# A two-layer graph network on one core: where each scatter waits for its table, and where node tile 23 is updated

## The chip, the core and the metric

The kernel runs on one NeuronCore of a Trainium2 chip. Its engines have queues of their own and meet only through semaphores: TensorE (PE, matrix products), VectorE (DVE), ScalarE (ACT), GpSimd (POOL), SyncE (SP, which here only issues transfers), and 16 DMA engines that all queues share. The metric is the device time of one launch in microseconds (us). Three runs of the kernel before took 2617.3, 2610.91 and 2610.54 us, median 2610.91.

## The reference, cut to what matters

There are 3125 nodes with 160 features and 100000 edges, sorted by `dst`. Two layers follow each other, each with a residual and a layer norm:

```python
x = layernorm(x + L0(x, node_vec1, edge_attr_4, edge_attr_8, ..., src, dst))
x = layernorm(x + L1(x, edge_attr_3, edge_attr_64, ..., src, dst))

# L0: an MLP with two gelus gives the edge weights; features are gathered by src
h = gelu(gelu(edge_scalar_attr @ Wfc1 / 8**.5) @ Wfc2 / 8);  w = h @ Wfc3 / 8
gs, gv = f_s[src], f_v[src]             # f = linear maps of x, scaled by node_vec1
mid = (products of w, gs, gv and edge_attr_4)
n = segment_sum(mid, dst) / 32**.5      # sum over the edges that END in a node
out = skip(x) + alpha(n) * (n @ Wl2)

# L1: the edge MLP has one relu; features are gathered by dst, summed by src
w = relu(edge_feature @ W_fc1) @ W_fc2
xs, xv = s[dst], v[dst]
tp = (products of w, xs, xv and the direction edge_attr / |edge_attr|)
agg = segment_sum(tp, src) / 32         # sum over the edges that START in a node
out = gated(agg @ W_out + skip(x))
```

All arithmetic is in float32.

## The kernel before, in words

**Units.** 128 edges are a tile, four tiles a group, two tiles a pair. Padded there are 784 tiles, 196 groups (`NGRP`) and 392 pairs (`NPAIR`). The nodes are 25 tiles of 128 (`NT`), numbered 0 to 24.

**First layer** (`fast()` on each engine, 196 groups and `SUM_LAG` = 2 steps to drain, numbered 0 to 197 and all written out). POOL gathers the rows of the source nodes with four indirect transfers for each group (L626). PE runs the MLP (`layer1`, `layer2`, `layer3`), DVE multiplies weights and gathered rows (`products`, L1404 and L1409, which waits for the gather), PE sums the products of a group per node (`tile_sums`, L865), ACT copies that out (L759), PE spreads it to a window of nodes (`window_sums`, L874 to L880), and DVE adds the window to the accumulators `acc_a` and `acc_b` (`add_window`, L1417). Because `dst` is sorted, a node tile is complete once enough groups are added. Then PE multiplies its accumulators by the output weights (`update`, L949 to L953), DVE forms the residual and the statistics (`updated`, L1365 to L1371), DVE finds the root by three Newton steps and normalises (`normalised`, L1376 to L1384), PE transposes the rows (`turn`), ACT copies them (`turned`), PE projects them for the second layer (`project`), ACT copies the results (`skipped`, `rows_out`, `crosses`), and SP stores the node tile's rows (`store_feat`, L427). `tile_at` places these steps for tiles 0 to 22 (`LOOPED`) between the groups. Tiles 23 and 24 come behind the last step: PE issues `update(23)`, `update(24)`, then `turn` and `project` of 23 and of 24; DVE issues `updated(23)`, `normalised(23)`, `updated(24)`, `normalised(24)`. `update(23)` needs 194 groups added, `update(24)` all 196. Tile 23 uses the PSUM bank `ps_nd`, tile 24 a part of `ps_w`. All engines then meet at the semaphore `joined`, and the second layer's first windows are loaded when all stored rows have landed.

**Second layer** (`second_layer`, 392 pairs and two steps to drain). PE gathers through one-hot matrices and computes the edge MLP and the messages (L1118, L1084, L1094, L1096), DVE multiplies (L1565) and finishes them (L1572, L1576), PE adds up messages of the same source node within a tile (L1105), ACT copies these sums to `summed` (L839), DVE works out the row indices `sidx` (L1583, L1586), and POOL scatters the sums with two indirect transfers that add into rows in HBM (L644).

**The four partial tables.** A transfer that adds must not meet another one in the same table. So pair `u` adds its tiles to tables 0 and 1 when `u` is even, to tables 2 and 3 when it is odd, and a table's next scatter waits until its last one has landed (`tab_in`, 16 for each). In `scatter` POOL waits for both of the pair's tables, then for `sidx`, and then issues both transfers. `settled` is a wait followed by an increment of the counter `passed`, which nobody waits for. POOL's loop has four pairs in a round, after four that are written out. `summed` and `sidx` have four buffers: ACT may write `summed` of pair `u` once both scatters of pair `u - 4` have landed.

**Behind the second layer** SP loads the four tables in five chunks (L568, each waits for its table's last scatter), PE and DVE add them, and gate, residual and norm follow (L1161 to L1697, L846, L851).

Of the kernel before, what the change touches and what calls it, by code (L numbers as in the profile page):

```python
# [31 lines left out]
NT = -(-N // P)  # L32
# [42 lines left out]
def since(eng, sem, count):  # L75

    if not isinstance(count, int) or count > 0:
        eng.wait_ge(sem, count)


def settled(eng, sem, count, passed):


    since(eng, sem, count)
    if not isinstance(count, int):
        eng.sem_inc(passed, 1)
# [33 lines left out]
def groups_before(u):  # L120

    return min(8 * (u + 1) + 2, NGRP)


def tile_at(s, lag, tiles=LOOPED):

    u, rest = divmod(s - lag - 5, 8)
    return u - 1 if rest == 0 and u - 1 in tiles else None
# [12 lines left out]
def gnn_kernel(nc, t, out):  # L141
    top = ExitStack()
    with top:
# [58 lines left out]
        with ExitStack() as cs:  # L202
# [381 lines left out]
            def _(pool):  # L584
# [52 lines left out]

                def scatter(u, j, r):
                    into = [(r * 2 + k) % NTAB for k in range(2)]
                    for k in range(2):  # L640
                        since(pool, tab_in[into[k]], 16 * (j * 2 + r // 2))
                    settled(pool, sidx_done, u + 1, passed)
                    for k in range(2):
                        pool.indirect_dma_start(  # L644
                            out=t["tabs"][into[k]],
                            out_offset=bass.IndirectOffsetOnAxis(ap=sidx[:, r, k:k + 1], axis=0),
                            in_=summed[:, r, k, 0:OW], in_offset=None, compute_op=ALU.add,
                        ).then_inc(tab_in[into[k]], 16)
# [236 lines left out]
            def _(pe):  # L885
# [53 lines left out]
                def update(u, bank, groups):  # L939

                    pe.wait_ge(acc_done, groups)
                    pe.wait_ge(r_ok, 6)
                    if u in OWN:
                        pe.wait_ge(res_ready, own_count(u) + 1)
                    if bank is ps_nd:
                        since(pe, y_done, u)
                    here = slice(u * P, u * P + P)
                    to_s, to_v = bank[:, 0:65], bank[:, 65:161]
                    pe.matmul(to_s, acc_a[:, 0, here], r_s[:, 0, :], start=True, stop=False)  # L949
                    pe.matmul(to_s, acc_b[:, 0, here], r_s[:, 1, :], start=False, stop=True)  # L950
                    pe.matmul(to_v, acc_b[:, 0, here], r_v[:, 0, :], start=True, stop=False)
                    for c in range(3):
                        last = pe.matmul(to_v, acc_a[:, c, here], r_v[:, 1 + c, :], start=False, stop=c == 2)  # L953
                    last.then_inc(r_ready, 1)
# [14 lines left out]
                def fast():  # L969
                    def step(s, j, r):  # L970
                        if runs(s, NGRP):
                            layer1(s, r, j)
                        v, _, vr = lagged(s, j, r, 1, 2)
                        if runs(v, NGRP):
                            layer3(v, vr)
                        u, _, ur = lagged(s, j, r, SUM_LAG, 2)
                        if runs(u, NGRP):
                            pe.wait_ge(g1_done, min(s + 1, NGRP))
                            since(pe, part_done, u)
                            pe.wait_ge(sel_ready, u + 1)  # L980
                            pe.wait_ge(prod_done, u + 1)
                            tile_sums(pe, ur, part_ready)
                        if runs(s, NGRP):
                            layer2(s, r)
                        if runs(u, NGRP):
                            pe.wait_ge(part_done, u + 1)
                            pe.wait_ge(place_ready, u + 1)
                            since(pe, acc_done, u)
                            window_sums(pe, parts[:, ur, :], place[:, u % 4, :, :], ur, agg_done)
                        v = tile_at(s, -2, OWN)  # L990
                        if v is not None:
                            pe.wait_ge(y_done, v)
                            own_term(v, v - OWN[0] + 1)
                        v = tile_at(s, 0)
                        if v is not None:
                            update(v, ps_nd, groups_before(v))
                        v = tile_at(s, 3)
                        if v is not None:
                            turn(v, ps_nd, tr_done)
                        v = tile_at(s, 4)  # L1000
                        if v is not None:
                            project(v, ps_nd, xt2_done, y_ready)
                    split_steps(pe, NGRP, SUM_LAG, step, head=NGRP)
                    for v in range(LOOPED[-1] + 1, NT):
                        update(v, node_bank(v), groups_before(v))
                    for v in range(LOOPED[-1] + 1, NT):
                        turn(v, node_bank(v), tr_done)
                        project(v, node_bank(v), xt2_done, y_ready)

# [177 lines left out]
            def _(dve):  # L1187
# [233 lines left out]
                def fast():  # L1421
                    def step(s, j, r):
                        if runs(s, NGRP):
                            since(dve, part_ready, s - 1)
                            select(s, r % 2, pad_off[:, bass.ds(s * G, G)], s + 1)
                            since(dve, agg_done, s - 3)
                            positions(r, slot_rel[:, bass.ds(s, 1)])
                        u, _, ur = lagged(s, j, r, SUM_LAG, 4)
                        if runs(u, NGRP):
                            base = dve.value_load(base_i[0:1, bass.ds(u, 1)], min_val=0, max_val=N)  # L1430
                            dve.wait_ge(agg_done, u + 1)
                            since(dve, acc_done, u)
                            add_window(ur % 2, base)
                        if runs(s, NGRP):
                            products(s, j, r)
                        if isinstance(s, int) and s == ROWS_FROM:
                            row_squares()
                        if isinstance(s, int) and s == ROWS_FROM + 1:
                            row_sums()
                        if isinstance(s, int) and s == ROWS_FROM + 2:  # L1440
                            row_last()
                        if isinstance(s, int) and s == ROWS_ROOT + 1:
                            row_inverse()
                        if isinstance(s, int) and s == ROWS_ROOT + 2:
                            row_newton()
                        if isinstance(s, int) and s == ROWS_ROOT + 3:
                            row_factor()
                        if isinstance(s, int) and s == ROWS_ROOT + 4:
                            row_dirs()
                        if s == RO_AT:  # L1450
                            clear_out()
                        if s == SH_FROM:
                            sh_squares()
                        if s == SH_FROM + 1:
                            sh_sums()
                        if s == SH_FROM + 2:
                            sh_last()
                        if s == SH_ROOT + 1:
                            sh_inverse()
                        if s == SH_ROOT + 2:  # L1460
                            sh_newton()
                        if s == SH_ROOT + 3:
                            sh_factor()
                        if s == SH_ROOT + 4:
                            sh_dirs()
                        v = tile_at(s, -2, OWN)
                        if v is not None:
                            own_part(v)
                        v = tile_at(s, 0)
                        if v is not None:  # L1470
                            updated(v, ps_nd)
                        v = tile_at(s, 1)
                        if v is not None:
                            normalised(v)
                    chained[0] = 0
                    split_steps(dve, NGRP, SUM_LAG, step, 4, head=NGRP)
                    for v in range(LOOPED[-1] + 1, NT):
                        updated(v, node_bank(v))
                        normalised(v)

                def general():
                    positions(0, lane_f[:, 0:1])
# [308 lines left out]
```

## Time and profile before

| what | value |
|---|---|
| median of three runs | 2610.91 us (2610.54 to 2617.3) |
| the profiled execution's own time | 2622.61 us |
| its span, first to last instruction | 2620.7 us |
| second layer's first scatter, start | 1086.59 us |
| last scatter's start | 2569.34 us |
| PE busy | 2431.0 us (93%) |
| POOL busy | 2006.8 us (77%) |
| DVE busy | 1637.9 us (62%) |
| ACT busy | 1001.4 us (38%) |
| granted TensorE clock, mean | 0.907 |

The busy time of PE is modelled, and an engine that is busy need not be the one that sets the pace. Idle time is listed before the instruction that it delayed, with what ended it; "issue" means that the profile shows nothing that the engine waited for. A name such as POOLq is the sequencer of that engine, which handles waits and branches and hands work to the engine. A DMA in the chain of waits runs from the start of the instruction that issued it to its landing.

### The profile page before, as it was taken

The numbers are of one execution on the slowest core, as the hardware profiler recorded it, in microseconds if no ns is written. First come the engines' busy times: TensorE is split into PE (matmuls) and PEld (weight loads), VectorE is DVE, ScalarE is ACT, GpSimd is POOL, SyncE is SP. The second block draws the span as 40 slices with busy tenths as digits, with TensorE's granted clock in tenths as the row PEclk, the third lists the DMA queues.
The fourth block names the chain that finished last, engine by engine and source line by source line (L and its number), as shares of the span: only waits on it lengthen the run. The fifth ranks groups of instructions, "written<-read, shape, count | busy, mean of one in ns | idle before, by whom it ended". The sixth has DMA issues, their size and how long they took to land.

```text
span 2620.7 us, 79078 instructions
## 1 busy us (share of the span) xinstructions
PE 2431.0 (93%) x24656; PEld 1890.5 (72%) x24656; DVE 1637.9 (62%) x4537; ACT 1001.4 (38%) x2591; POOL 2006.8 (77%) x1630
## 2 busy tenths in 40 slices
PE   8789898888889898899999999999999999999996
PEld 5445555555455554799999999999888888888882
DVE  4768556565565565466666666666666666666654
ACT  2232333323233322344444444444444444444432
POOL 4767777777777776388888888888888888888884
PEclk6778778878788878799999999999999999999998
DMA  7344444444444444488888888888888888888877
GB/s 225 96 134 129 131 116 133 131 117 131 125 121 128 129 118 121 102 144 143 142 144 139 144 144 142 143 142 144 140 138 143 139 139 143 139 140 140 139 108 197
DMA packets 396790, 357.86 MB, mean 137 GB/s; under 512 B 60784, under 2 KB 347472, under 8 KB 396400
## 3 DMA queue, kind: packets, MB, share of 16 engines
q0 software_dynamic: 150528, 141.40, 37.8%
q1 hardware_dynamic: 241584, 209.82, 28.9%
q10 hardware_dynamic: 4544, 4.93, 0.6%
q8 instruction: 75, 1.23, 0.2%
q14 instruction: 59, 0.48, 0.1%
HBM read 248.16 MB, written 133.44 MB: 146 GB/s over the span
## 4 chain that ended last, share of the span: by engine, by line
POOL 28%; issue 24%; PE 23%; DMA 17%; DVE 5%; SPq 1%; ACT 1%; POOLq 1%; DVEq 0%; ACTq 0%
POOL tab L644 15%; DMA tab<-summed,sidx 12%; POOL gat L626 12%; PE ps_o L1096 3%; DMA gat<-f,gidx 3%; PE ps_w L1084 3%; PE ps_d L1105 2%; PE ps_o L1094 2%; PE ps_w L931 2%; PE ps_x L1118 2%; DVE feats L1409 2%; PE ps_hy L865 1%; PE ps_h L924 1%; PE ps_h L918 1%; PE ps_x L1058 1%
## 5 line engine op out<-in xcount | busy, mean ns | idle before, releaser
L644 POOL DMA_INDIRECT tab<-summed,sidx x784 | 1226.6, 1565 | 280.3 <-issue 210.6
L626 POOL DMA_INDIRECT gat<-f,gidx x784 | 751.2, 958 | 272.6 <-issue 224.6
L1565 DVE TENSOR_TENSOR prod<-ps_w,xg 128x768 f32<-128x768 f32 x392 | 375.5, 958 | 168.2 <-PE ps_w L1084 145.4
L1096 PE MATMUL ps_o<-ro_v,prod 128*128 128x96 f32 x3136 | 479.1, 275 | 0.0
L1096 PEld LDWEIGHTS ps_o<-ro_v,prod 128*128 128x128 f32 x3136 | 414.1, 192 | 0.0
L1084 PE MATMUL ps_w<-hid,wf 64*128 64x128 f32 x4704 | 368.9, 289 | 2.3 <-ACT hid L821 2.0
L1084 PEld LDWEIGHTS ps_w<-hid,wf 64*128 64x128 f32 x4704 | 293.7, 187 | 70.9 <-issue 42.2
L1094 PE MATMUL ps_o<-ro_s,prod 96*128 96x96 f32 x1568 | 330.2, 292 | 13.0 <-DVE msg L1576 12.0
L839 ACT ACTIVATE summed<-ps_d 128x386 f32<-128x386 f32 x392 | 193.0, 492 | 384.5 <-DMA tab<-summed,sidx 311.3
L820 ACT ACTIVATE xg<-ps_x 128x768 f32<-128x768 f32 x392 | 296.3, 808 | 111.4 <-PE ps_x L1118 102.7
L1105 PE MATMUL ps_d<-msg,same 128*128 128x193 f32 x1568 | 333.0, 334 | 3.7 <-ACT summed L839 3.5
L1404 DVE TENSOR_TENSOR feats<-ps_w,gat 128x512 f32<-128x512 f32 x196 | 135.2, 690 | 260.2 <-DMA gat<-f,gidx 131.3
L1094 PEld LDWEIGHTS ps_o<-ro_s,prod 96*128 96x128 f32 x1568 | 235.9, 190 | 62.5 <-issue 19.3
L833 ACT ACTIVATE msg<-ps_o 128x192 f32<-128x192 f32 x392 | 130.3, 332 | 332.3 <-PE ps_o L1096 325.2
L1105 PEld LDWEIGHTS ps_d<-msg,same 128*128 128x128 f32 x1568 | 247.7, 191 | 4.9 <-issue 4.3
L865 PE MATMUL ps_hy<-feats,sel 128*32 128x320 f32 x1568 | 182.8, 545 | 54.8 <-DVE feats L1409 47.6
L1583 DVE SCALAR_TENSOR_TENSOR moved<-summed,rank_i,rel_f 128x2 f32<-128x2 f32 x392 | 86.8, 221 | 216.8 <-ACT summed L839 199.2
L931 PE MATMUL ps_w<-w,h 64*128 64x192 f32 x1568 | 219.6, 405 | 0.0
L759 ACT ACTIVATE parts<-ps_hy 128x320 f32<-128x320 f32 x196 | 85.7, 437 | 337.0 <-PE ps_hy L865 327.6
L1409 DVE TENSOR_TENSOR feats<-ps_w,gat 128x384 f32<-128x384 f32 x392 | 198.4, 548 | 0.0
L1118 PE MATMUL ps_x<-hot,xt 32*128 32x128 f32 x4704 | 187.8, 289 | 3.3 <-DMA xt<-feat 3.3
L1572 DVE TENSOR_TENSOR ash<-ps_o,sh 128x192 f32<-128x192 f32 x392 | 139.1, 355 | 73.7 <-ACT msg L833 67.0
(271 smaller groups left out, 3106.3 us busy)
## 6 DMA issues: line engine op xcount, KB each, us to landing
xt<-in_src_rows SPq DMA_DIRECT2D x196, 256.0 KB
xt<-feat SPq DMA_DIRECT2D x784, 36.0 KB
xt<-in_ea SPq DMA_DIRECT2D x196, 128.0 KB
feat<-xt SPq DMA_DIRECT2D x25, 576.0 KB
hot_dst<-in_dst_rows SPq DMA_DIRECT2D x98, 128.0 KB
gat<-f,gidx POOLq DMA_INDIRECT x784
hot_dir<-sh_rows SPq DMA_DIRECT2D x98, 128.0 KB
xt<-hot_dst SPq DMA_DIRECT2D x196, 64.0 KB
```

The costliest lines, as they stand in the source:

```text
L626: pool.indirect_dma_start(out=gat[:, r % 4, k, :], out_offset=None, in_=t["f0"], in_offset=bass.IndirectOffsetOnAxis(ap=gidx[:, r // 4, at ...
L644: pool.indirect_dma_start(out=t["tabs"][into[k]], out_offset=bass.IndirectOffsetOnAxis(ap=sidx[:, r, k:k + 1], axis=0), in_=summed[:, r, k ...
L820: act.activation(xg[:, r, 2 * i:2 * i + 2, :], ps_x4[:, 2 * i:2 * i + 2, 0:3 * P], ACT.Copy)
L865: last = pe.matmul(ps_p[32 * k:32 * k + 32, 0:FEAT], sel[:, r, k, :, :].rearrange("p w c -> p (w c)"), feats[:, r, k, :], start=True, stop ...
L931: last = pe.matmul(ps_w[r][:, k, 0:192], h2[h:h + S, r, P * (k % 2):P * (k % 2) + P], w3[h:h + S, :], start=True, stop=True)
L1084: last = pe.matmul(ps_w4[:, h, P * c:P * c + P], wf2[rows_h, c, :], hid[rows_h, r // 2, at], start=True, stop=True)
L1094: pe.matmul(ps_o[:, k, 0:96], prod[0:96, ur % 2, k, 0, :], ro_s[0:96, :], start=True, stop=True)
L1096: last = pe.matmul(ps_o[:, k, 96 + 64 * c:192 + 64 * c], prod[:, ur % 2, k, 1 + c, :], ro_v[:, c, :], start=True, stop=True)
L1105: last = pe.matmul(ps_d[:, k, 0:LW], same[:, ur // 2, ur % 2 * 2 + k, :], msg[:, ur % 2, k, :], start=True, stop=True)
L1118: last = pe.matmul(ps_x4[:, k, P * c:P * c + P], tabw[rows_k, r, CHUNK[c]:CHUNK[c] + P], hot[rows_k, r, :], start=True, stop=True)
L1409: last = dve.tensor_tensor(feats[:, h, :, to:to + 96].rearrange("p k (c u) -> p k c u", c=3), ps_w[h][:, :, at:at + V].unsqueeze(2).to_bro ...
L1565: dve.tensor_tensor(prod[:, r % 2, :, :, :].rearrange("p k c e -> p k (c e)"), ps_w4[:, :, 0:3 * P], xg[:, r // 2, r % 2 * 2:r % 2 * 2 + 2 ...
```

## The change

In `scatter` POOL now waits for `sidx` first, and then, ahead of each of the two transfers, for that transfer's own table. In the loop both of these waits carry an increment of `passed`; before, one did.

In the first layer node tile 23 is updated inside the last steps: PE issues `update(23)` at step 196 behind `window_sums` of group 194; DVE issues `updated(23)` at step 195, behind `add_window` of group 193 and ahead of `products` of group 195, and `normalised(23)` at step 196, behind `add_window` of group 194. Behind the steps remain `update(24)`, `updated(24)` and `normalised(24)`, and `turn` and `project` of both tiles in the order of before.

```diff
                 def scatter(u, j, r):
                     into = [(r * 2 + k) % NTAB for k in range(2)]
+                    pool.wait_ge(sidx_done, u + 1)
                     for k in range(2):
-                        since(pool, tab_in[into[k]], 16 * (j * 2 + r // 2))
-                    settled(pool, sidx_done, u + 1, passed)
-                    for k in range(2):
+                        settled(pool, tab_in[into[k]], 16 * (j * 2 + r // 2), passed)
                         pool.indirect_dma_start(
...
                         if v is not None:
                             update(v, ps_nd, groups_before(v))
+                        if s == NGRP:
+                            update(NT - 2, ps_nd, groups_before(NT - 2))
...
                     split_steps(pe, NGRP, SUM_LAG, step, head=NGRP)
-                    for v in range(LOOPED[-1] + 1, NT):
-                        update(v, node_bank(v), groups_before(v))
-                    for v in range(LOOPED[-1] + 1, NT):
+                    update(NT - 1, node_bank(NT - 1), groups_before(NT - 1))
+                    for v in range(NT - 2, NT):
                         turn(v, node_bank(v), tr_done)
                         project(v, node_bank(v), xt2_done, y_ready)
...
                             add_window(ur % 2, base)
+                        if s == NGRP - 1:
+                            updated(NT - 2, ps_nd)
+                        if s == NGRP:
+                            normalised(NT - 2)
                         if runs(s, NGRP):
                             products(s, j, r)
...
                     split_steps(dve, NGRP, SUM_LAG, step, 4, head=NGRP)
-                    for v in range(LOOPED[-1] + 1, NT):
-                        updated(v, node_bank(v))
-                        normalised(v)
+                    updated(NT - 1, node_bank(NT - 1))
+                    normalised(NT - 1)
```

## Rows read from the trace of the kernel before

**Rows 1.** The page: chain shares by engine, and the costliest group (busy, mean ns | idle).

```profile
POOL 28%; issue 24%; PE 23%; DMA 17%; DVE 5%; SPq 1%; ACT 1%; POOLq 1%; DVEq 0%; ACTq 0%
...
L644 POOL DMA_INDIRECT tab<-summed,sidx x784 | 1226.6, 1565 | 280.3 <-issue 210.6
```

**Rows 2.** Line L644: its idle time (us, times), and who waited for it.

```profile
  issue: 210.6, 649
  DVE sidx L1586: 38.0, 38
  DMA tab<-summed,sidx: 31.6, 97
...
  ACT summed L839: 311.3, 212
```

**Rows 3.** Windows of L644: stretch, POOL busy (count), clock, DMA share, GB/s.

```profile
1444.30:1474.10 29.80, 24.94 (x16) 1.00 0.85 144
1086.50:2571.00 1484.50, 1226.58 (x784) 1.00 0.82 139
```

**Rows 4.** Chain of waits around a late pair: start us, us, what.

```profile
2328.15 5.33 DMA tab<-summed,sidx
...
2333.66 0.73 issue
2334.39 1.29 POOL tab L644
```

**Rows 5.** Chain of waits around a pair in time.

```profile
1444.40 3.66 DMA tab<-summed,sidx
...
1449.99 1.56 POOL tab L644
```

**Rows 6.** Chain of waits around the last pair.

```profile
2566.70 0.03 POOLq L97
...
2567.48 1.56 POOL tab L644
...
2569.34 5.99 DMA tab<-summed,sidx
...
2575.34 0.36 SPq L568
```

**Rows 7.** Windows of L1565, one for each pair: stretch, DVE busy (count).

```profile
1150.30:1820.50 670.20, 172.41 (x180) 1.00 0.83 143
```

**Rows 8.** Timeline of PE at the first layer's end: start, us, idle before.

```profile
1038.87 0.35 PE L880 MATMUL ps_pg<-place,parts 128*64 128x72 f32 x4
1044.51 1.29 PE L865 MATMUL ps_hy<-feats,sel 128*32 128x320 f32 x8 [5.30 <-DVE feats L1409]
...
1046.87 0.51 PE L880 MATMUL ps_pg<-place,parts 128*64 128x72 f32 x4
...
1048.70 1.49 PE L953 MATMUL ps_nd<-r_v,acc_a 128*128 128x96 f32 x6
```

**Rows 9.** Timeline of DVE in the same stretch.

```profile
1042.74 0.69 DVE L1404 TENSOR_TENSOR feats<-ps_w,gat 128x512 f32<-128x512 f32 x1 [4.42 <-DMA gat<-f,gidx]
...
1044.42 0.17 DVE L1417 TENSOR_TENSOR acc_b<-acc_b,ps_pg 128x24 f32 x1
1047.53 0.23 DVE L1417 TENSOR_TENSOR acc_a<-acc_a,ps_pg 128x72 f32 x1 [2.94 <-PE ps_pg L880]
...
1050.22 0.16 DVE L1365 TENSOR_TENSOR nst<-ps_nd,a_col 128x1 f32<-128x1 f32 x1 [2.38 <-PE ps_nd L953]
...
1051.86 0.15 DVE L1376 TENSOR_SCALAR seed<-ntmp 128x1 int32<-128x1 int32 x1
...
1054.43 0.15 DVE L1365 TENSOR_TENSOR nst<-ps_w,a_col 128x1 f32<-128x1 f32 x1
```

**Rows 10.** Chain of waits from there to the second layer.

```profile
1058.76 0.42 PE ps_w L959
...
1063.15 2.82 DMA feat<-xt
```

## The prediction

> **What bounds the kernel now.** I read the page's chain of waits first: POOL has its largest share, and the costliest group is POOL's scatter, 784 transfers of 1.565 us mean, 1226.6 us busy and 280.3 us idle before them [rows 1]. The list of what ended that idle time says "issue" 649 times for 210.6 us [rows 2]: 0.32 us each, so most of it is a fixed gap and not a wait. The windows give the size. In a quiet stretch 16 scatters take 29.80 us, 1.8625 us a step, with 24.94 / 16 = 1.559 us busy and the rest, 0.30 us, gap; all 784 lie in 1484.50 us [rows 3]. So POOL works back to back in the second layer. Upstream is ahead of it: ACT's copy into `summed` waits 311.3 us for landings [rows 2], which is the four-buffer ring being full. DVE's product, one for each pair, comes 180 times in 670.20 us, 3.723 us a pair, where the ring is not yet full [rows 7]; POOL's two steps are 3.725 us. The two paces are almost equal, and POOL is the slower.
>
> What is not back to back is the lateness. First and last scatter start at 1086.59 us and 2569.34 us, 1482.75 us apart. 783 steps of 1.8625 us are 1458.3 us; the 784 transfers are 1.565 - 1.559 = 0.006 us longer in the mean than in the quiet stretch, 4.7 us in all. That leaves 1482.75 - 1458.3 - 4.7 = 19.7 us in which POOL stood idle beyond its gap.
>
> The chain of waits shows why. A late pair starts at 2334.39 us. Its release is a landing: a scatter that started at 2328.15 us and landed 5.33 us later, at 2333.48 us; the pair starts 0.91 us behind that [rows 4]. Steps back at 1.86 us, 2328.15 us is not the last scatter into the pair's first table (due a step earlier, at about 2326.3 us) but the one into its second. A pair in time shows the same wait: landing 1444.40 + 3.66 = 1448.06 us, start 1449.99 us, 1.93 us later [rows 5]. So POOL is late exactly where the second table's landing takes over 3 x 1.86 - 0.91 = 4.68 us, and that table isn't needed until 1.86 us later.
>
> **Part 1, the scatter's waits.** Removed from ahead of the first transfer: the wait for the second table. A table's next scatter is due four steps, 7.45 us, behind its last one. The longest landing that I read is 5.99 us [rows 6]; with the reaction of 0.91 us that is 6.90 us, so neither table's wait reaches the due time, by 0.55 us at the worst. All 19.7 us can go.
>
> Added: one increment a pair, and a wait between the two transfers. Behind that wait on POOL stand the second transfer, the next pair's `sidx` wait, and nothing else; who waits for them is ACT's `summed`, four pairs ahead. What hides the added work is that the sequencer hands transfers over early. At the last pair the loop's branch, which stands behind both transfers in program order, runs at 2566.70 us, while the pair's first scatter starts only at 2567.48 us [rows 6]: both were handed over before the first ran. From release to start is 0.91 us and holds a wait, an increment and the hand-over [rows 4], and there is 3.73 us for each pair. I cost it at nothing. Without that cover the second transfer would start 0.91 us behind the wait and not 0.30 us behind the first, 0.61 us more a pair: that is the rival below.
>
> What is late next? `sidx`. If the front end alone set the pace, the last pair would come 391 x 3.723 = 1455.7 us behind the first, against POOL's 1458.3 + 4.7 = 1463.0 us; so POOL stays the bound, by 7 us over the layer. Since the paces are this close, POOL may now and then catch up with `sidx`; I keep 2 us back for that. Bounds: 0 (the landings get longer and take it all) and 19.7 us. I take 17.7 us, near the upper end, because the row at which the lateness is read is the very wait that moves.
>
> A sentence on the notes: the Trainium skill, "DMA: Bandwidth & Descriptors", section "SWDGE vs HWDGE vs iDMA", says that only one queue is allocated for the transfers that POOL issues. By that rule a first transfer that is issued earlier only queues behind the last pair's second one, its landing comes no sooner, and the 19.7 us could come back as longer landings; nothing in the trace shows this, since there no scatter is issued ahead of a late landing.
>
> **Part 2, node tile 23.** Between the end of `window_sums` of group 194 (1038.87 + 0.35 = 1039.22 us) and 1044.51 us PE stands idle, as DVE waits for the last gather until 1042.74 us [rows 8, 9]. `update(23)` now falls into this hole. It took from 1047.38 us (end of L880) to 1050.19 us, 2.8 us [rows 8]; but the same window sums took 0.35 us ahead of the hole and 0.51 us behind it [rows 8], so I scale to 0.35 / 0.51, 1.9 us, and it ends at 1041.1 us; at the slower speed at 1042.0 us. `updated(23)` took 1051.86 - 1050.22 = 1.64 us [rows 9]: it ends at 1042.8 us, where the gather lands at 1042.7 us. So `products` of group 195, queued behind it on DVE, is late by about 0.1 us, by 1.0 us at the slower speed.
>
> `normalised(23)`, 1054.43 - 1051.86 = 2.57 us [rows 9], follows `add_window` of group 194 (end 1044.59 us) and ends at 1047.2 us. Queued behind it is `add_window` of group 195, which waits for PE until 1047.53 us in any case [rows 9]. Hidden, with 0.3 us to spare.
>
> Behind the last window PE then issues `update(24)` at once, at about 1047.9 us (`add_window` of group 195 starts at 1047.53 us and has two short instructions [rows 9]), 2.8 us long, so `updated(24)` starts at 1050.7 us and not at 1054.43 us [rows 9]: 3.7 us earlier. Its 18 linked instructions follow as before, to the transpose of tile 24 at 1058.76 us, which moves to 1055.1 us [rows 10]. The tile's store to HBM (1063.15 us, landed at 1065.97 us [rows 10]) and all behind it move with it. `turn` and `project` of 23 now run beside DVE's work on 24: they need PE from 1050.7 us and ACT until about 1055 us, in time. ACT, POOL and SP get no instruction more; SP's store of 23 moves up with them. I take 3.6 us; bounds 2.6 us (PE slow in the hole) and, if the hole did not exist in another execution, 0.
>
> **Sum.** 17.7 + 3.6 = 21.3 us. The profiled execution lasted 2622.61 us, 1.9 us more than its span, and would become 2601.3 us. The end follows the last scatter's landing, whose tables SP then loads [rows 6], so the shift arrives whole. The median of the runs is 11.7 us below the profiled execution; taken off the median the sum gives 2589.6 us. I predict 2590 us, with its own range from 2583 to 2595 us.
>
> **The rivals.**
> - *Less lateness without the profiler.* I can't see where the 11.7 us between profiled and plain runs lie. If all of it is scatters that land later under the profiler, 19.7 - 11.7 = 8.0 us are left to gain in part 1: 2610.9 - 8.0 - 3.6 = 2599 us. For it: landings vary from 3.66 to 5.99 us [rows 5, 6], and only the long ones cost. Against it: a few hundredths of a us on each of 1568 POOL transfers would explain the 11.7 us as well. Half-way cases, and a front end that paces POOL more often than I allow, lie here too. Chance 0.22, 2595 to 2603 us.
> - *The lateness moves.* Landings get longer by as much as the issue gets earlier, over 6.5 us, and the second transfer waits in place of the first. Part 1 gives nothing: 2610.9 - 3.6 = 2607 us. Against it: 5.99 us is the longest landing read. Chance 0.08, 2603 to 2618 us.
> - *The wait in the middle is not covered.* Place: POOL between the two transfers. If the sequencer passes a wait only when the transfer ahead of it has run, each second transfer pays 0.61 us: 388 x 0.61 = 237 us, 2610.9 + 237 - 3.6 = 2844 us. It decides as soon as the hand-over of the second transfer comes later than 0.91 us ahead of POOL's becoming free. Against it: the branch row [rows 6]. Chance 0.05; a small part of this price is enough to end slower.
> - *More than the sum*, if PE also runs tile 24's steps at the faster speed: below 2583 us, 0.03.
>
> **How the numbers follow.** Forecast 0.62, rivals 0.22, 0.08, 0.05 and 0.03. From 2583 to 2603 us lies 0.84. A difference of 0.3%, 7.8 us, can be told from none: faster (below 2603.1 us) 0.62 + 0.22 + 0.03 = 0.87, same 0.08, slower 0.05.
>
> **What would show it.** In the profile after: the idle time ahead of L644 down by 17 to 20 us; no first transfer of a pair 0.9 us behind a landing of its second table; first to last scatter 1465 us apart. First scatter at 1083 us; tile 24's L1365 at 1050.7 us, tile 23's at 1041 us, ahead of the last L1404. The prediction is wrong if second transfers of a pair show gaps over 0.3 us, if many scatters wait for `sidx`, or if the last gather's `products` starts a us later behind its landing than now.

## The result and the profile after

The changed kernel took 2604.22 us (median of 12 runs, 2596.25 to 2609.97) against 2610.72 us for the kernel before (12 runs, 2604.42 to 2617.30): a ratio of 0.9974 [0.9965, 0.9984]. It took 6.5 us less, where 21 us were forecast. That lies 9.2 us above the forecast's own range (2583 to 2595 us), and it is less than the 7.8 us that the prediction had set as the least that it would tell from none; the interval does leave out a ratio of 1. The profiled execution of after lasted 2609.97 us and that of before 2622.61 us: 12.6 us between two single executions.

From the page of after: the chain's shares by engine, and the groups of the scatter and of the first layer's gather (busy, mean ns | idle).

```profile
PE 68%; POOL 10%; issue 8%; DVE 7%; DMA 5%; SPq 1%; ACT 1%; DVEq 0%; ACTq 0%; POOLq 0%
...
L643 POOL DMA_INDIRECT tab<-summed,sidx x784 | 1224.1, 1561 | 262.4 <-issue 179.7
L626 POOL DMA_INDIRECT gat<-f,gidx x784 | 750.4, 957 | 282.5 <-issue 226.1
```

The scatter's line by itself in after: what ended POOL's idle time ahead of it (us, times), and who waited for it.

```profile
L643 POOL DMA_INDIRECT tab<-summed,sidx x784: 1555/1561/1966, 1093.2 to 2555.5; - x196
  issue: 179.7, 587
  DMA tab<-summed,sidx: 46.3, 152
  DVE sidx L1589: 36.4, 45
...
  ACT summed L838: 31.1, 66
```

Against [rows 1, 2] the idle time fell from 280.3 to 262.4 us, and what is left of it, but for 22.8 us ahead of the first scatter, is the fixed gap: landings now end 152 of the gaps, at 46.3 / 152 = 0.30 us each, which is no longer than any other gap. `summed` waits 31.1 us for landings where it waited 311.3 us, so the ring of four is hardly ever full. The chain runs through PE (68%) where it ran through POOL, "issue" and DMA: the front end and POOL are now nearly level, and waits for landings of the tables have almost gone from the path (1%, in before 12%).

The second layer cut in four, each stretch from the start of one scatter to that of another (us, POOL busy (transfers), clock, DMA share, GB/s), first in before, then in after.

```profile
1086.57:1457.42 370.85, 308.16 (x196) 1.00 0.83 142
1457.42:1823.38 365.96, 305.69 (x196) 1.00 0.84 143
1823.38:2197.00 373.62, 306.54 (x196) 1.00 0.82 140
2197.00:2569.32 372.32, 304.62 (x195) 0.99 0.79 131
sum 1482.75, POOL 1225.02; mean POOL 306.25
```

```profile
1093.13:1460.53 367.40, 306.38 (x196) 1.00 0.82 142
1460.53:1825.86 365.33, 305.63 (x196) 1.00 0.83 143
1825.86:2192.03 366.17, 306.48 (x196) 1.00 0.83 143
2192.03:2555.48 363.45, 304.07 (x195) 1.00 0.80 136
sum 1462.35, POOL 1222.56; mean POOL 305.64
```

First to last scatter fell by 20.4 us, and 16.3 us of it come from the second half (745.94 to 729.62 us), where before's ring is full. In this pair of profiles the second layer thus gave more than the 17.7 us that were forecast: POOL idled 17.9 us less, and its transfers took 2.5 us less (1226.6 and 1224.1 us). The rest went elsewhere: the gathers of the first layer took 1005.1 us from first to last instead of 995.7 us, in steps that the change does not touch (+9.4 us; the L626 row's idle time is 282.5 us, in before it was 272.6 us); from the last gather to the second layer's set-up on POOL after took 23.5 us and not 26.1 us (-2.6 us); the tail behind the last scatter grew by 0.8 us, and the start is 0.2 us shorter. So +9.4 - 2.6 - 20.4 + 0.8 - 0.2 = -13.0 us, the difference of the two spans (2620.7 and 2607.7 us).

The end of the first layer in after. The chain of waits first (start us, us, what), then DVE's timeline (start, us, idle before).

```profile
1041.85 2.75 DMA gat<-f,gidx
...
1049.92 1.29 PE ps_nd L952 x6
...
1052.68 0.16 DVE ntmp L1371
1052.87 0.33 DVE feats L1404
```

```profile
1051.24 0.16 DVE L1365 TENSOR_TENSOR nst<-ps_nd,a_col 128x1 f32<-128x1 f32 x1 [3.66 <-PE ps_nd L952]
...
1052.87 0.69 DVE L1404 TENSOR_TENSOR feats<-ps_w,gat 128x512 f32<-128x512 f32 x1
...
1057.71 0.23 DVE L1417 TENSOR_TENSOR acc_a<-acc_a,ps_pg 128x72 f32 x1 [0.44 <-PE ps_pg L879]
...
1061.00 0.16 DVE L1365 TENSOR_TENSOR nst<-ps_w,a_col 128x1 f32<-128x1 f32 x1 [2.97 <-PE ps_w L952]
```

The last gather started at 1046.85 us and landed at 1051.34 us. `products` of the last group (L1404, 1052.87 us) has no idle time before it: it stood behind `updated(23)`, 1.53 us later than its data. In before it started 0.09 us behind the landing, and the landing was on the chain [rows 9]; here the chain passes from PE's `update(23)` to DVE, and the last gather isn't on it.

### The profile page after: what moved, and what is told of

It reads as the page before. It is cut to its first block, busy times and chain, and to the rows that moved or that the text cites. A ratio compares the mean times of both kernels' runs of the same rounds, so it can differ in the third digit from the quotient of the medians.

```text
span 2607.7 us, 79078 instructions
## 1 busy us (share of the span) xinstructions
PE 2444.6 (94%) x24656; PEld 1899.1 (73%) x24656; DVE 1648.3 (63%) x4537; ACT 1008.2 (39%) x2591; POOL 2006.1 (77%) x1630
## 4 chain that ended last, share of the span: by engine, by line
PE 68%; POOL 10%; issue 8%; DVE 7%; DMA 5%; SPq 1%; ACT 1%; DVEq 0%; ACTq 0%; POOLq 0%
PE ps_o L1096 13%; PE ps_w L1084 13%; PE ps_d L1105 10%; PE ps_o L1094 9%; POOL gat L626 9%; PE ps_x L1118 7%; DMA gat<-f,gidx 3%; PE ps_x L1058 3%; PE ps_w L930 3%; DVE feats L1409 2%; PE ps_hy L864 2%; PE ps_h L923 2%; PE ps_h L917 1%; DMA tab<-summed,sidx 1%; PE ps_pg L879 1%
## 5 line engine op out<-in xcount | busy, mean ns | idle before, releaser
L643 POOL DMA_INDIRECT tab<-summed,sidx x784 | 1224.1, 1561 | 262.4 <-issue 179.7
L626 POOL DMA_INDIRECT gat<-f,gidx x784 | 750.4, 957 | 282.5 <-issue 226.1
L1404 DVE TENSOR_TENSOR feats<-ps_w,gat 128x512 f32<-128x512 f32 x196 | 135.1, 689 | 261.3 <-PE ps_w L930 141.3
L930 PE MATMUL ps_w<-w,h 64*128 64x192 f32 x1568 | 228.3, 419 | 0.0
L930 PEld LDWEIGHTS ps_w<-w,h 64*128 64x128 f32 x1568 | 156.3, 228 | 29.6 <-issue 12.8
```

The source lines that it names most:

```text
L626: pool.indirect_dma_start(out=gat[:, r % 4, k, :], out_offset=None, in_=t["f0"], in_offset=bass.IndirectOffsetOnAxis(ap=gidx[:, r // 4, at ...
L643: pool.indirect_dma_start(out=t["tabs"][into[k]], out_offset=bass.IndirectOffsetOnAxis(ap=sidx[:, r, k:k + 1], axis=0), in_=summed[:, r, k ...
L930: last = pe.matmul(ps_w[r][:, k, 0:192], h2[h:h + S, r, P * (k % 2):P * (k % 2) + P], w3[h:h + S, :], start=True, stop=True)
```

## The experiments

Two theories stood at first. Lateness is the time that POOL stood idle beyond the fixed gap ahead of a scatter. **A**: the mechanism of both parts is as forecast, and the size of the lateness varies from one execution to the next, the profiled one of before having the most. **B**: moving the waits gives less than the lateness, since landings get longer or POOL then waits for something else.

**One part alone, both, and none.** `e1_scatter_only` takes only the first hunk of the diff (`scatter`), `e2_tile23_only` only the others, `e3_both_again` is after once more, and `e4_before_again` is before once more, against itself.

> Only the scatter's waits are moved; node tile 23 is updated where it was before. Theory 1 (the lateness of 19.7 us that the profile of before shows is there in every execution, and the slower first layer of the changed kernel's profile is chance): about 18 us faster than before, ratio 0.993. Theory 2 (most of that lateness belongs to the one execution that was profiled; a typical one has about 4 us of it): 3 to 6 us faster, ratio about 0.998. In both, first to last scatter is 1462 to 1466 us apart in this profile.

> Only node tile 23 is updated earlier; the scatter's waits are as before. Theory 1 (the hole before the last gather hides most of it): 2.5 to 3.6 us faster, ratio about 0.999. Rival (the added steps push the last products back and make the first layer slower, as the profile of the changed kernel with its first scatter 6.6 us later could suggest): 2 to 7 us slower, ratio 1.001 to 1.003. From the last gather's start to the meeting of the engines, before 26.1 us and after 23.5 us: theory 1 expects 23 to 24 us here, the rival 26 us or more.

> The changed kernel once more, unaltered. Ratio 0.9974 again within 0.001. Its profile shows whether the first scatter at 1093 us is this kernel's own (then 1092 to 1094 us again) or varies between executions with the first layer's gathers (then anything from 1080 to 1093 us). First to last scatter 1462 to 1464 us.

> The kernel before once more, unaltered, as a control: ratio 1.000 within 0.001. Theory 1 expects first to last scatter 1480 to 1485 us apart again, with 19 to 20 us of idle time beyond the fixed gap. Theory 2 expects 1463 to 1470 us, with 1 to 8 us.

Beside the same runs of before (2618.44 us), the scatter alone gave 0.9952 [0.9934, 0.9970], tile 23 alone 1.0002 [0.9990, 1.0015], both 0.9955 [0.9939, 0.9971], and before against itself 0.9995 [0.9983, 1.0008]. So all of the gain that can be measured is in the scatter: 0.48% of 2618 us are 12.6 us, 8 to 17. Tile 23's move gives nothing that can be measured; its interval goes from 2.6 us gained to 3.9 us lost. The two lines of the scatter in e2 and e4, whose waits are those of before, and in e1:

```profile
L644 POOL DMA_INDIRECT tab<-summed,sidx x784: 1556/1562/2096, 1097.9 to 2569.8; - x196
```

```profile
L644 POOL DMA_INDIRECT tab<-summed,sidx x784: 1556/1562/2030, 1089.0 to 2565.2; - x196
```

```profile
L643 POOL DMA_INDIRECT tab<-summed,sidx x784: 1555/1561/1955, 1091.2 to 2553.6; - x196
```

First to last scatter: 1471.9, 1476.2 and 1462.4 us. The program of before, run again, was 6.6 us shorter there than in the profile on which the prediction rests (1482.75 us, [rows 3]); with the waits moved it was 1462.4 us in e1, e3 and after alike. That speaks for A.

Several expectations were missed. e1's ratio lies between those of its two theories. e2 is neither 2.5 us faster nor 2 us slower, and took 24.9 us from the last gather's start to the meeting of the engines, between the 24 us of its theory and the 26 us of the rival. e3's ratio is 0.9955 and not 0.9974 within 0.001, and its first scatter at 1090.3 us shows that 1093 us is not this kernel's own. e4's 1476.2 us, with 12.0 us of lateness, lies between its two theories as well.

**Does a full ring make the lateness?** In before the lateness comes late in the layer. `e5_hold_before` is before, and `e6_hold_scatter_only` is e1, with POOL held once, at the layer's first pair, until four pairs' `sidx` are ready. The front end then has its lead from the start.

```diff
                 def scatter(u, j, r):
                     into = [(r * 2 + k) % NTAB for k in range(2)]
+                    if isinstance(u, int) and u == 0:
+                        pool.wait_ge(sidx_done, 4)
```

> The kernel before, with one wait added: POOL holds its first scatter until pair 3's row indices are there, some 11 us, so that the four buffers of summed are full from the start. Theory (the lateness comes once the ring is full; 1.5 to 2.4 us of idle time beyond the gap for every 105 us then, under 1 us before): 20 to 32 us of lateness over the layer, first to last scatter 1483 to 1495 us, kernel slower by 11 us plus 8 to 18 us, ratio 1.007 to 1.011. Rival (lateness belongs to the later part of the layer, to rows or to the memory traffic there, whatever the ring does): 8 to 19 us of it as before, 1471 to 1483 us, slower by 11 us alone, ratio 1.004.

> The same hold in the kernel in which only the scatter's waits are moved. Theory: a full ring costs nothing there, first to last scatter 1462 to 1464 us; against the kernel before 11 us lost and 8 to 19 us of lateness gained, ratio 0.997 to 1.001. Rival (a full ring paces POOL by itself): over 1470 us.

The times: 1.0076 [1.0061, 1.0090] in e5 and 1.0015 [1.0002, 1.0027] in e6, the latter just above what was expected. Both start their first scatter some 11 us later behind the set-up (33.6 and 34.1 us, 22.8 us in before), which is the hold itself. The scatter's line in e5:

```profile
L646 POOL DMA_INDIRECT tab<-summed,sidx x784: 1549/1561/2092, 1096.0 to 2576.5; - x196
```

The scatter's line in e6:

```profile
L645 POOL DMA_INDIRECT tab<-summed,sidx x784: 1550/1562/2087, 1105.8 to 2573.4; - x196
  issue: 141.1, 462
  DMA tab<-summed,sidx: 89.5, 294
...
  ACT summed L840: 311.1, 236
```

This tells the causes apart. `summed` waited 311.1 us for landings, as long as in before (311.3 us, [rows 2]): the ring was just as full. In e6 96 landings of a second table took over 4.68 us, more than in any other profile. Yet none of the 294 gaps that a landing ended was longer than the fixed one (89.5 / 294 = 0.30 us), and no pair was late. In e5, with the waits of before, first to last scatter took 1480.5 us and 17.9 us of that was lateness. Both numbers lie in the rival's range (1471 to 1483 us, 8 to 19 us). Against the rival stand the ratio, whose interval leaves out the rival's 1.004, and the place: in e5 the lateness sets in at 1411 us, earlier than in any profile of before. So the ring's being full is when lateness comes, and the wait for the second table is what makes it.

First to last in e6 is 1467.6 us, 5.2 us more than in after; that is outside the 1462 to 1464 us of the theory, and short of the rival's 1470 us. The excess is in the transfers themselves: 35 took more than 1.62 us on POOL, against 8 in after and 15 in e5, and all 784 took 1230.3 us against 1224.1 us in after. Why they did is not shown, and e6 is one profile.

e5's first to last fell short of what its theory expected: the lead that is left from the hold is 6.7 to 6.9 us over the first 300 us (from the start of the instruction that writes a pair's `sidx` to the pair's first transfer, the median of 28 pairs), and the lateness in those three windows 0.3 us in all; from 1411 us on the lead is 7.8 us and more, and the lateness 0.9 to 2.6 us in each window of 105 us.

**Tile 23 where it can't be in the way.** `e7_tile23_later` is after with `updated(23)` moved behind `products` of the last group and `add_window` of group 194, and `normalised(23)` behind the last `add_window`; `e8_both_third` is after, beside it.

```diff
-                        if s == NGRP - 1:
-                            updated(NT - 2, ps_nd)
                         if s == NGRP:
+                            updated(NT - 2, ps_nd)
+                        if s == NGRP + 1:
                             normalised(NT - 2)
```

> The changed kernel with node tile 23's DVE steps each placed behind a window's addition, where DVE waits for PE in any case: updated(23) at step 196 behind add_window of group 194 and so behind the last products, normalised(23) at step 197 behind add_window of group 195. Theory (in the changed kernel updated(23) holds the last products back by 1.1 to 2.5 us and normalised(23) the last window's addition by 0.3 us): last products within 0.2 us of the gather's landing; from that landing to the store of tile 24 15 to 16.5 us, where the profiles so far have 18.3 to 20.5 us with the old order and 18.1 to 19.4 us with the changed one; 2 to 4 us faster than the changed kernel, ratio to before 0.993 to 0.996. Rival (the order on DVE does not matter, PE's slow clock sets this stretch): 18 us or more.

> The changed kernel, unaltered, on the same chip as the one with tile 23 placed later. First to last scatter 1462 to 1463 us; from the last gather's landing to the store of tile 24 18 to 19.5 us, products held back by 1 us or more; ratio to before 0.9955 to 0.9975.

The times: 0.9953 [0.9941, 0.9965] in e7 and 0.9958 [0.9945, 0.9971] in e8, 2602.82 and 2602.89 us. DVE's timeline in e7:

```profile
1048.31 0.69 DVE L1404 TENSOR_TENSOR feats<-ps_w,gat 128x512 f32<-128x512 f32 x1 [5.49 <-DMA gat<-f,gidx]
...
1050.08 0.15 DVE L1365 TENSOR_TENSOR nst<-ps_nd,a_col 128x1 f32<-128x1 f32 x1
...
1056.39 0.16 DVE L1365 TENSOR_TENSOR nst<-ps_w,a_col 128x1 f32<-128x1 f32 x1 [0.41 <-PE ps_w L952]
```

`products` waits for its gather again and starts 0.09 us behind the landing (1048.22 us), and tile 24's L1365 follows 8.2 us behind it, against 9.7 us in after and 11.8 us in before [rows 9]. From landing to tile 24's store it is 16.9 us in e7, 18.4 us in after, 20.1 us in e8 and 20.5 us in before. The order works as meant, though e7's stretch is 0.4 us longer than expected and e8's 0.6 us. But the 2 to 4 us that it was to save against after don't show in the time: the six and five runs are spread over 7.5 and 4.3 us, and the gathers ahead of the stretch took 999.5 us in the profile of e7 and 991.9 us in that of e8.

**How much does the lateness vary?** Four further profiles: before twice, e7 and after once more.

> The kernel before, a further profile. Theory (lateness begins when POOL's lag behind the row indices has grown to about 7.2 us and the ring is full; when that is differs between executions): first to last scatter 1470 to 1483 us, lateness 7 to 20 us, nearly all of it after the median lag has passed 7.2 us, and more of it the earlier that happens. Rival (19 us is the rule and the 8.5 and 12 us seen since are exceptions): 1480 us or more.

> The same once more, so that the spread over executions of the kernel before rests on four profiles: 1470 to 1483 us again.

> The kernel with tile 23's DVE steps behind the windows' additions, a further profile: from the last gather's landing to tile 24's store 16 to 17 us again (16.9 us the first time), products within 0.2 us of the landing, first to last scatter 1462 to 1463 us.

> The changed kernel, a further profile: from the last gather's landing to tile 24's store 18 to 20 us, products held back by 1 to 3 us, first to last scatter 1462 to 1463 us.

They took 2621.52, 2617.22, 2602.05 and 2599.75 us, beside one run of before at 2607.26 us. The two profiles of before as e9 and e10 show the scatter in the same four stretches:

```profile
1091.41:1460.66 369.25, 307.27 (x196) 1.00 0.82 143
1460.66:1827.89 367.23, 306.21 (x196) 1.00 0.83 143
1827.89:2198.52 370.63, 306.82 (x196) 1.00 0.83 141
2198.52:2566.80 368.28, 304.06 (x195) 0.99 0.79 133
sum 1475.39, POOL 1224.36; mean POOL 306.09
```

```profile
1091.26:1458.80 367.54, 306.58 (x196) 1.00 0.82 142
1458.80:1826.23 367.43, 305.91 (x196) 1.00 0.83 143
1826.23:2192.92 366.69, 306.39 (x196) 1.00 0.82 143
2192.92:2563.02 370.10, 304.96 (x195) 0.99 0.79 132
sum 1471.76, POOL 1223.83; mean POOL 305.96
```

Against after, e9 loses 4.5 and 4.8 us in the third and the fourth quarter, e10 0.5 and 6.7 us; before lost 7.5 and 8.9 us. In the first half the three lose 2.2 to 4.1 us. Counted transfer by transfer:

| kernel (profile) | first to last scatter, us | landings of a second table over 4.68 us | first transfers late | lateness, us |
|---|---|---|---|---|
| before | 1482.8 | 74 | 63 | 19.3 |
| before (e4) | 1476.2 | 55 | 45 | 12.0 |
| before (e9) | 1475.4 | 59 | 52 | 12.8 |
| before (e10) | 1471.8 | 38 | 38 | 9.6 |
| tile 23 alone (e2) | 1471.9 | 44 | 37 | 8.5 |
| before, held (e5) | 1480.5 | 80 | 71 | 17.9 |
| after | 1462.4 | 54 | 4 | 1.3 |
| scatter alone (e1) | 1462.4 | 55 | 4 | 1.3 |
| tile 23 later (e7) | 1462.3 | 66 | 4 | 1.3 |
| after (e12) | 1462.3 | 58 | 4 | 1.4 |
| scatter alone, held (e6) | 1467.6 | 96 | 0 | 0.0 |

(Late is over 0.05 us beyond the gap of 0.30 us.) With the waits of before, nearly all late transfers stand behind a long landing of the second table (59 of 63 in before); with the waits moved the long landings are still there, 54 to 96 of them, and cost nothing: no more than four pairs are late, for 1.3 or 1.4 us in all. The three profiles of after and e7 that the table leaves out (e3, e8 and e11) have four late pairs each too, and 1462.3 to 1462.4 us. No second transfer of a pair is late in any profile. The expectations of these four on the scatter's length held. That on e12's first layer did not: `products` was 0.4 us late there and the stretch to the store 17.3 us, since `update(23)` ran at the faster clock, as its rows on PE show.

```profile
1040.26 0.44 PE L948 MATMUL ps_nd<-r_s,acc_a 128*128 128x65 f32 x2
...
1041.00 0.83 PE L952 MATMUL ps_nd<-r_v,acc_a 128*128 128x96 f32 x6
```

In after the same instructions took longer:

```profile
1048.12 0.35 PE L879 MATMUL ps_pg<-place,parts 128*64 128x72 f32 x4
1048.40 0.62 PE L948 MATMUL ps_nd<-r_s,acc_a 128*128 128x65 f32 x2
...
1049.71 1.49 PE L952 MATMUL ps_nd<-r_v,acc_a 128*128 128x96 f32 x6
```

## Why the prediction was off: right mechanism, two mis-sized terms

**The mechanism of part 1 was right.** POOL was late exactly behind the second table's landing, and with the wait moved it isn't. The forecast of 1465 us from first to last scatter came out at 1462.35 us, that of the idle time (down by 17 to 20 us) at 17.9 us. The cover in the middle of the pair held: no second transfer late, so the rival at 2844 us is out. The lateness did not move either: the longest landing is 5.59 us in after, 5.99 us before [rows 6], and no profile with the waits moved has one over 5.86 us. The measured 2604.2 us lies in the range of that rival, 2603 to 2618 us, but its mechanism isn't what happened. The Trainium skill's rule in "DMA: Bandwidth & Descriptors", section "SWDGE vs HWDGE vs iDMA", on one queue for POOL's transfers might have brought that; these landings show no sign of it.

**The step that failed first is the size of part 1's term**, "I take 17.7 us". The 19.7 us from which it was taken were those of one execution, and that one has the most lateness of five with these waits in which POOL wasn't held: 19.3, 12.8, 12.0, 9.6 and 8.5 us. Their first-to-last times average 1475.6 us; 1475.6 - 1462.3 = 13.3 us is what the moved wait gives in the mean, and e1's measured 12.6 us agree. The step behind it, "taken off the median the sum gives 2589.6 us", took the 11.7 us by which the profile exceeded the median off both kernels, as if none of it were lateness. The profiled execution was longer than each of the three runs known then, which should have warned me; it was longer than the other nine too (2604.42 to 2617.30 us in all). The rival "less lateness without the profiler" had this arithmetic and gave 2599 us. That executions differ is shown. Whether the profiler adds to it is open: e4's profile lasted 2618.10 us, where the median of its runs is 2618.24 us, but e9 and e10 lasted 14.3 and 10.0 us longer than the one run of before beside them. What the prediction held against this rival was mis-sized: 11.7 us over 1568 transfers are 0.0075 us each, not a few hundredths.

**The second is part 2's cover.** The 3.6 us themselves were right where nothing stands in front of `products`: five of the seven profiles with the order of before take 20.49 or 20.50 us from the last landing to tile 24's store, and e7 and e11, where `products` comes first, 16.90 and 16.89 us. What failed is "`products` of group 195 ... is late by about 0.1 us, by 1.0 us at the slower speed". `update(23)` was costed at 1.9 us; in after the granted clock was 1.0 (2.4 GHz) until 1048.5 us and 0.5 (1.2 GHz) from there, so that it took from 1048.40 to 1051.20 us, the 2.8 us of [rows 8], and the landing came 4.5 us behind the gather's start and not 5.0 us as in before. The hole, from the end of `window_sums` of group 194 to the landing, was thus 2.9 us long, where [rows 8, 9] have 3.4 us. `products` was 1.5 us late, the sign that the prediction had named for being wrong, and 18.38 us were left: 2.1 us gained, 3.6 less 1.5. In the other profiles with after's order (e3, e2, e8 and e12) `products` came 1.2, 2.6, 3.2 and 0.4 us behind its landing, and the stretch took 18.1, 19.4, 20.1 and 17.3 us. The clock alone does not explain these. In e3 `update(23)` ran at the faster clock, in 1.6 us, but `window_sums` ended only 1.9 us ahead of the landing at 1049.42 us:

```profile
1047.13 0.35 PE L879 MATMUL ps_pg<-place,parts 128*64 128x72 f32 x4
...
1048.15 0.83 PE L952 MATMUL ps_nd<-r_v,acc_a 128*128 128x96 f32 x6
```

The hole was 1.9 us in e2, 1.3 us in e8 and 2.8 us in e12. In e1 there was none (`window_sums` ended 1.5 us behind the landing), and before's 3.4 us is the second longest of the 14 profiles, behind e7's 3.6 us. So the hole, like the lateness, was read from one favourable execution.

The mean of the five stretches is 18.7 us, that of the seven with the old order 20.1 us (in e1 and e4, at 18.3 and 19.6 us, the faster clock lasted longer): 1.4 us gained. The two terms are thus 13.3 + 1.4 = 14.7 us, not 21.3 us.

**What stays open.** The two terms account for 6.6 us of the 14.8 us by which the gain was forecast too large; 8.2 us stay open. 14.7 us off 2610.7 us would be 2596 us; measured were 2604.2 us, and in two later comparisons ratios of 0.9955 and 0.9958 (11 to 12 us). 14.7 us are a ratio of 0.9944, inside e3's [0.9939, 0.9971], just outside e8's [0.9945, 0.9971] and clearly outside [0.9965, 0.9984]. The three comparisons ran beside different runs of before (medians 2610.7, 2618.4 and 2614.5 us), so part of it may lie there. If the timed runs of before in the first comparison had less lateness than any profile has, as their distance to the profile suggests, the rest would follow too; but a timed run keeps no record of its scatters, and none of the runs shows it. Nor do they show what sets in which execution landings grow long early.

## What to carry to other kernels

A wait belongs right ahead of the one transfer that needs it: here the same landings cost 8 to 19 us or nothing. A stall that comes from two almost equal paces is a sample, so read its size from several profiles before it becomes a term, and where the profiled execution is longer than all timed ones, take the difference off the stall first. Work put into a hole ahead of an in-order engine's critical instruction has to fit the shortest hole that several profiles show, at the slower clock; behind that instruction it cost nothing here (e7 and e11).

## What the runs showed that I had not expected

Lateness in before waits for a state. In windows of 28 pairs (105 us), while the median lead of `sidx` over the first transfer is under 7.5 us, POOL mostly loses under 1 us in each; from 7.7 us on, with the ring full, 0.7 to 2.9 us. It set in at 1823 us in before, at about 2036 us in e4 and 2246 us in e10. A late transfer lengthens its own lead, so this number alone does not tell cause from effect. It shows in `summed` of before too, which waits 7.2 us for the scatters from 1409 to 1829 us, and 297.1 us for those from 1840 us on:

```profile
L644 POOL DMA_INDIRECT tab<-summed,sidx x225: 1555/1561/1959, 1409.4 to 1829.0; - x113
...
  POOL tab L644: 9.7, 32
  ACT summed L839: 7.2, 9
```

```profile
L644 POOL DMA_INDIRECT tab<-summed,sidx x377: 1555/1561/2029, 1840.3 to 2558.2; - x189
...
  ACT summed L839: 297.1, 187
```

The landing of a scatter of one size goes by its place in the round of eight (four pairs): in windows of 56 scatters the medians go from 3.6 us at some places to between 4.4 and 5.2 us at others, and which place is slow shifts with that lead. At a lead of about 7.8 us the slowest is the second transfer of the round's first pair (4.6 to 5.0 us in before). The old wait made the round's third pair wait for it, and 40 of before's 63 late pairs are third ones.

And the first layer's gathers took 991.9 to 1006.4 us in 14 profiles of programs that are alike there, 999.0 us in the mean: more than the whole of part 2 could give.
